# Row products moved to the convolutions' PSUM buffer, and a PReLU's negative part made by GpSimd

## The diff under test

The row products are written to `conv_ps` instead of `ln2_ps`, after the 1x1 convolution has been read (`z2`), and the next 3x3 convolution waits until they have been read (`rw`). TensorE transposes `xm` before the row products instead of after them. ScalarE evicts the products (`agg`, `rw`) after `xt1` instead of before its first standard deviation. The negative part of the first PReLU, `neg1`, is made by GpSimd instead of VectorE, directly before the addition that uses it.

```diff
@@ gpsimd
             def body(k, at, turn):
                 if there(k, 2):
+                    after(pool, S["z1"], k - 1)
+                    pool.sem_inc(S["still"], 1)
+                    pool.tensor_scalar(neg1[:, :], z1[:, :], 0.0, excess_slope1, ALU.min, ALU.mult).then_inc(S["neg1"], 1)
                     after(pool, S["neg1"], k - 1)
@@ tensor
                     after(pe, S["sg1"], k - 1)
                     after(pe, S["z1"], k - 2)
                     after(pe, S["z2"], k - 3)
+                    after(pe, S["rw"], k - 5)
...
                     last.then_inc(S["conv2"], 1)
+                if there(k, 4):
+                    after(pe, S["xm"], k - 3)
+                    after(pe, S["tn"], k - 4)
+                    turned(ln2_ps[:, :], xm[:, at % 2, :], S["xT2"])
                 if there(k, 5):
                     after(pe, S["tn"], k - 4)
+                    after(pe, S["z2"], k - 2)
+                    after(pe, S["rw"], k - 5)
                     for j in range(BLK):
-                        last = pe.matmul(ln2_ps[:, j*ROW:(j+1)*ROW], tn[:, (at - 5) % 2, j*P:(j+1)*P], wg[:, :], start=True, stop=True)
+                        last = pe.matmul(conv_ps[:, j*ROW:(j+1)*ROW], tn[:, (at - 5) % 2, j*P:(j+1)*P], wg[:, :], start=True, stop=True)
                     last.then_inc(S["rows"], 1)
-                if there(k, 4):
-                    after(pe, S["xm"], k - 3)
-                    after(pe, S["rw"], k - 4)
-                    turned(ln2_ps[:, :], xm[:, at % 2, :], S["xT2"])
@@ vector
-                    after(v, S["z1"], k - 1)
-
-                    v.tensor_scalar(neg1[:, :], z1[:, :], 0.0, excess_slope1, ALU.min, ALU.mult).then_inc(S["neg1"], 1)
@@ scalar
-                if there(k, 5):
-                    q = (at - 5) % 2
-                    after(act, S["rows"], k - 4)
-                    need(act, S["str%d" % q], stored(at, turn, 5))
-
-                    act.activation(agg[...], ln2_ps[...], ACT.Identity)
-                    act.activation(rw[...], ln2_ps[...], ACT.Identity).then_inc(S["rw"], 1)
                 if there(k, 0):
                     one = normal(xt1, ...)
                     next(one)
...
                 if there(k, 0):
                     next(one, None)
+                if there(k, 5):
+                    q = (at - 5) % 2
+                    after(act, S["rows"], k - 4)
+                    need(act, S["str%d" % q], stored(at, turn, 5))
+
+                    act.activation(agg[...], conv_ps[...], ACT.Identity)
+                    act.activation(rw[...], conv_ps[...], ACT.Identity).then_inc(S["rw"], 1)
                 if there(k, 4):
                     two = normal(xt2, ...)
```

More of the change, by code:

```diff
@@ L401, in body @@
                     act.activation(xn[:, p, :], ln1_ps[:, p, :], ACT.Identity, bias=shift[:, 0:1]).then_inc(S["xn"], 1)
-                if there(k, 5):
-                    q = (at - 5) % 2
-                    after(act, S["rows"], k - 4)
-                    need(act, S["str%d" % q], stored(at, turn, 5))
-                    act.activation(agg[:, bass.ds((k - 5) * BLK, BLK), :], ln2_ps[:, 0:BLK*ROW].rearrange("p (b r) -> p b r", r=ROW)[:, :, 0:16], ACT.Identity)
-                    act.activation(rw[:, q, :, :], ln2_ps[:, 0:BLK*ROW].rearrange("p (b r) -> p b r", r=ROW), ACT.Identity).then_inc(S["rw"], 1)
                 if there(k, 0):
@@ L418, in body @@
                     next(one, None)
+                if there(k, 5):
+                    q = (at - 5) % 2
+                    after(act, S["rows"], k - 4)
+                    need(act, S["str%d" % q], stored(at, turn, 5))
+                    act.activation(agg[:, bass.ds((k - 5) * BLK, BLK), :], conv_ps[:, 0:BLK*ROW].rearrange("p (b r) -> p b r", r=ROW)[:, :, 0:16], ACT.Identity)
+                    act.activation(rw[:, q, :, :], conv_ps[:, 0:BLK*ROW].rearrange("p (b r) -> p b r", r=ROW), ACT.Identity).then_inc(S["rw"], 1)
                 if there(k, 4):
```

## The computation

```python
x = x + _L0_conv_ref(_ln_c(x), ...)     # first part
t = _to_tokens(x)
t = t + _L0_ffn_ref(_ln_t(t), ...)      # attention and experts, begins with x_flat @ W_gat

def _L0_conv_ref(x, ...):
    out1 = _binact(x + _cb(b11))
    out1 = _conv(out1, _binweight(w1), 1, gr1)       # 3x3
    out1 = _bn(out1, g1m, be1m, m1m, v1m)
    out1 = out1 + x + _cb(b12)
    out1 = jnp.where(out1 > 0, out1, _cb(a1) * out1) + _cb(b13)   # first PReLU
    out2 = _binact(out1 + _cb(b21))
    out2 = _conv(out2, _binweight(w2), 1, gr2)       # 1x1
    out2 = _bn(out2, g2m, be2m, m2m, v2m)
    out2 = out2 + out1 + _cb(b22)
    return jnp.where(out2 > 0, out2, _cb(a2) * out2) + _cb(b23)   # second PReLU
```

## Where the time went without the edit

| what | value |
|---|---|
| median of 3 runs | 8242.69 us (8241.07 to 8252.06) |
| the profiled execution: time, span | 8248.96 us, 8247.2 us |
| TensorE, VectorE, ScalarE, GpSimd busy between 150 and 850 us (700 us) | 604.9, 596.8, 549.4, 386.0 us |
| granted TensorE clock, 150 to 850 us; 850 to 940 us (the last rounds) | 0.87; 0.72 |
| VectorE `m_neg` L338, one instruction | 1687 ns |
| GpSimd L198 `m_out`, L203 `m_xin`, L208 `m_xm`, one | 2353, 2844, 2365 ns |
| TensorE waits for ScalarE's `m_rw` ahead of L225, 150 to 850 us | 43.2 us in 51 waits |

### One profiled run, no edit

How to read it: one execution, slowest core, us unless ns; L and a number is a source line. 1 busy time by engine, 2 the same in 40 slices (tenths; PEclk the granted TensorE clock), 3 DMA queues, 4 the chain that set the end, 5 groups by cost and what they waited for, 6 DMA issues and landing times. The chain is left out here.

```text
span 8247.2 us, 54271 instructions
## 1 busy us (share of the span) xinstructions
PE 3295.9 (40%) x14835; PEld 2046.7 (25%) x14835; DVE 3596.0 (44%) x6923; ACT 1953.1 (24%) x3827; POOL 4930.8 (60%) x4845
## 2 busy tenths in 40 slices
PE   7888696999002221212222121222212222112079
PEld 4655474666000010101001010000101001001078
DVE  7888699999542221222212122221222222154265
ACT  6777453454001110111101111110111111001011
POOL 4555200000477777777777777777777777787642
PEclk8888798999555665656666565665656566556589
DMA  3444321222111111212212121221212112111267
GB/s 101 122 121 124 101 94 58 77 77 76 38 30 42 40 48 36 48 36 48 48 36 48 36 48 35 48 48 35 48 36 48 41 43 48 35 33 40 64 220 229
DMA packets 344318, 533.74 MB, mean 65 GB/s; under 512 B 159339, under 2 KB 235930, under 8 KB 319066
## 3 DMA queue, kind: packets, MB, share of 16 engines
q1 hardware_dynamic: 196210, 471.31, 16.6%
q0 software_dynamic: 147824, 59.44, 7.1%
HBM read 299.94 MB, written 230.45 MB: 64 GB/s over the span
## 5 line engine op out<-in xcount | busy, mean ns | idle before, releaser
L1136 POOL DMA_INDIRECT e_got<-rows,e_index x4352 | 4184.9, 962 | 1326.1 <-issue 1326.1
L1584 PE MATMUL ex_y_ps<-ex_hh,w_w 128*128 128x512 f32 x1024 | 635.1, 753 | 3790.0 <-ACT ex_hh L1602 3784.3
L1207 DVE TENSOR_TENSOR e_adv<-e_got,e_near 128x256 f32<-128x256 f32 x68 | 53.7, 789 | 3038.9 <-DMA e_got<-rows,e_index 2962.7
L1584 PEld LDWEIGHTS ex_y_ps<-ex_hh,w_w 128*128 128x128 f32 x1024 | 240.0, 244 | 4146.0 <-ACT ex_hh L1602 3837.3
L1151 ACT ACTIVATE e_index<-p_index 128x64 int32 (+1 forms) x68 | 17.3, 256 | 3889.7 <-DMA e_got<-rows,e_index 3889.7
L1566 PE MATMUL ex_hid_ps<-ex_tn,w_w 128*128 128x512 f32 x1024 | 593.5, 710 | 225.0 <-DMA ex_tn<-norm 225.0
L505 PEld LDWEIGHTS o_y_ps<-w_w,o_hh 128*128 128x128 f32 x4096 | 536.5, 192 | 257.8 <-issue 236.5
L660 POOL DMA_DIRECT2D keys<-s_upper x1 | 0.8, 779 | 990.3 <-DVEq L776 990.3
L505 PE MATMUL o_y_ps<-w_w,o_hh 128*128 128x128 f32 x4096 | 541.4, 275 | 16.8 <-ACT o_hh L525 16.8
L491 PE MATMUL o_hid_ps<-o_tn,w_w 128*128 128x512 f32 x1024 | 525.8, 595 | 3.1 <-DMA o_tn<-norm 3.1
L1619 DVE SCALAR_TENSOR_TENSOR ex_z<-ex_y_ps,w_b,ex_gate 128x512 f32<-128x512 f32 x192 | 144.2, 751 | 718.7 <-PE ex_y_ps L1584 718.7
(11 more groups left out here) (370 smaller groups left out, 5961.7 us busy)
## 6 DMA issues: line engine op xcount, KB each, us to landing
e_got<-rows,e_index POOLq DMA_INDIRECT x4352, 2.4
kept<-o_kept SPq DMA_DIRECT2D x64, 1024.0 KB, 4.4
ex_gate<-gate SPq DMA_DIRECT2D x64, 1024.0 KB, 6.5
c_kept<-kept SPq DMA_DIRECT2D x64, 1024.0 KB, 5.6
sums<-e_out SPq DMA_DIRECT2D x68, 768.0 KB, 3.5
m_xin<-in_x_dram SPq DMA_DIRECT2D x64, 512.0 KB, 4.7
mid<-m_xm SPq DMA_DIRECT2D x64, 512.0 KB, 2.9
norm<-m_tn SPq DMA_DIRECT2D x64, 512.0 KB, 4.9
```

What stands on the lines that cost most here:

```text
L1136: pool.indirect_dma_start(got[:, at % 2, c, :], None, rows_d, bass.IndirectOffsetOnAxis(ap=index[:, at % 2, c:c+1], axis=0)).then_inc(S["g ...
L1584: last = pe.matmul(self.y_ps[:, :], self.weights.w2[:, e, f, :], self.hh[:, e % 2 * HID + f, :], start=(f == 0), stop=(f == HID - 1))
```

## Expected

The prediction took a data loop through the mixer's 3x3 convolution, not a full engine, as the bound. 4.3 us later less 0.8 gives 3.5, plus 1.3 for the clock 4.8 us a round, 290 us: 8530 us, range 8430 to 8620.

## On the chip

New time over old: 1.024, so slower.

| kernel | median | against the kernel before, same chip |
|---|---|---|
| before | 8243.57 us (8 runs) | |
| changed | 8443.24 us (8 runs, 8440.17 to 8444.34) | 1.024 [1.0229, 1.0251] |

What follows compares the result with a forecast made beforehand.

Steps and rivals of the forecast that it cites:

- Direction and place: Mixer round: the next 3x3 convolution waits for `rw`, starting 4.3 us later; net 3.5 us a round, 210 us slower.
- TensorE's wait of 0.81 us for `xt2`: TensorE in the mixer round: this wait goes, so about 0.8 us of the 4.3 us comes back.
- The 60 rounds: Mixer: one steady round per image, about 60, by which the cost of a round is multiplied.
- the row products hide behind `neg2` and `xt1`: TensorE in the mixer round: the row products, 1.96 us, add nothing, hidden behind ScalarE's `neg2` and `xt1`.
- The negative part: Mixer: 1.60 us leaves VectorE with little gain, as `tn` waits for `xt2`; GpSimd gets about 2.8 us and has room.
- The loop named at the start: Old 13.7 us mixer round: closes through 3x3 convolution, eviction, `tn`, row products, their eviction, transposition of `xm`, next convolution.
- The clock term: 3x3 convolution on TensorE: more idling lowers the clock, up to 2 us more; 1.3 us a round taken as estimate.
- The rival: Mixer: `rw` doesn't hold the next convolution; 2.4 us less a round, 145 us, 8100 us; faster by over 0.2%: 0.04.

## Looking back

### Why the prediction was right, and what it mis-sized

**Main cause.** The row products had been put into the PSUM buffer of the convolutions, so the next 3x3 convolution waits until ScalarE has read them (its instruction `rw`). ScalarE reads them only behind `neg2` and the eight activations of `xt1`, and `neg2` waits for `z2`, late in VectorE's order. The kernel took 8443.24 us against 8243.57: a steady round went from 13.7 to 17.04 us, and by the traces the stage behind the mixer's 64 images begins 189.8 us later. With this half of the change alone it took 8442.16 us (before on that chip: 8250.69); with the whole change but `rw` moved ahead of `xt1` on ScalarE 8384.23 us; with `z2` moved ahead of the moments on VectorE and `neg2` and `rw` ahead of `xt1`'s deviation as well 8263.71 us.

**Direction and place, right.** The prediction laid the new order over the old times: `z2` ends, `neg2`, `xt1`, `rw`, and only then the convolution, 4.3 us later than before, of which TensorE's wait of 0.81 us for `xt2` comes back. That gave 3.5 us a round and 210 us. Measured are 17.04 - 13.7 = 3.3 us a round and 200 us. The 60 rounds were a round figure: the trace has 59 with 198 us more, the last four rounds, in which the pipeline drains, are 11.5 us shorter, and 5.6 us lie behind the mixer, with no cause found. It also said that the row products hide behind `neg2` and `xt1`; in the trace they end at 619.19 and are read at 620.61.

**The negative part, right.** The prediction said that VectorE's 1.6 us bring little, as `tn` waits for the transposed `xt2` anyway, and that GpSimd has room. With that half alone the kernel took 8250.13 us against 8250.69, and VectorE waited 1.5 us more for the transposition in each round. One size was off: it counted 2.8 us for the operation on GpSimd, from its neighbour with one operation; min and mult together took 3.71 us. GpSimd is busy 461 us / 41 = 11.2 us of each 17.0 us round, and the difference cost nothing here.

**The loop named at the start, wrong.** The prediction said that the old round closes through the 3x3 convolution, `tn`, the row products, their eviction and the transposition of `xm`. On TensorE that way had 0.8 us to spare, its wait for `xt2`. Over VectorE (`z1`, the negative part, `tn`) it had no gap in the round read, but when the negative part left VectorE the kernel kept its time, so it was not what held the round. The loop that did was `tn`, moments, `z2`, `neg2`, `xt1`, deviation, `xt2`, its transposition, `tn` (506.51 to 520.11, 13.60 us); neither the negative part nor the wait of 0.85 us for `rw` ahead of the transposition of `xm` lay on it. The sum came out nearly whole because the 0.81 us was counted back.

**The clock term, mis-sized.** The prediction put 1.3 us a round, 80 of the forecast 290 us, on the convolution running longer at the low level (0.43 us a matmul), since TensorE idles more ahead of it. The granted clock over 150 to 850 us did fall from 0.87 to 0.80, but the convolution took 5.87 us in the round read, against the 5.71 us that the prediction started from: 0.16 us of the 1.3. By the mean of the stretch (busy time of the convolution by rounds) it is 240.1 / 41 = 5.86 us after and 264.6 / 51 = 5.19 us before, 0.67 us. The mean clock of a stretch did not tell how one operation fares: the transpositions of `xm` even ran faster, 276 ns each against 361. Without the term the forecast would have been 8453 us, 10 us above the measured time; with it, it was 8530, 87 us above, and the measured 8443 lay near the low end of the range, 8430 to 8620. It lies inside only because the range reached below the sum without the clock term; that is luck, not a hit of the 8530.

**The rival, fallen.** The other side (8100 us) needed `rw` not to hold the convolution. The trace shows TensorE waiting for it ahead of all 41 convolutions between 150 and 850 us, 81.8 us in all.

### What to carry to other kernels

When a result moves into a buffer that another step reuses, its reader joins the path of that step: look where that reader stands in its engine's order, and what stands ahead of it, before counting the wait that was saved. Laying the new order over the old timestamps gave the cost of a round to within 5% (3.5 us against a mean of 3.36); an extra charge for the clock, taken from another stretch, spoiled it. Follow one loop until it has no gap before saying what bounds a round: work taken from an engine that fills 85% of its time gave nothing here, as that loop ran past it.

### What the runs showed of the hardware that was not expected

Two short VectorE instructions stood still behind a GpSimd instruction: the negative part and `nb`, a product of 8 columns. Both read SBUF alone. Before the change the negative part on VectorE took 1.69 us in the mean (86.0 us for 51), while GpSimd's `xm` addition was under way as it began: in the round read it ran from 518.57 to 520.17, and the addition ended at 519.61. With nothing on GpSimd at that time, in the changed kernel with the negative part put back on VectorE, the same instruction took 0.76 us. In the changed kernel `nb`, 0.17 us elsewhere, shows the same, and ends just as GpSimd's `out1` addition has:

```profile
615.45 2.35 POOL L201 TENSOR_TENSOR m_out<-m_neg,m_z 128x1024 f32<-128x1024 f32 x1
...
616.86 0.97 DVE L333 SCALAR_TENSOR_TENSOR m_nb<-m_mv,m_rs 128x8 f32<-128x8 f32 x1
...
617.75 1.67 DVE L318 BATCH_NORM_STATS2 m_stats<-m_ln_ps 128x6 f32<-128x128 f32 x8
617.79 2.85 POOL L206 TENSOR_SCALAR m_xin<-m_xin,m_der 128x1024 f32<-128x1024 f32 x1
```

617.83 is 0.03 us behind the addition's end at 617.80. `nb` took 0.56 us in the mean of the changed kernel's stretch and 0.17 before, where GpSimd's `out1` was over by then; here `neg2` ended at 617.90 and hid it. `z2`, which has one input in PSUM, took 1.25 us under the same addition (from 615.47), as it did before the change.

The Trainium skill, page "SBUF — State Buffer", section "Who interferes with whom", says that a VectorE instruction with two SBUF inputs contends with a GpSimd instruction that reads SBUF. The rows on `nb` and GpSimd's addition agree. Of VectorE's 2-port modes, which a `tensor_scalar` can enter, the same section of the Trainium skill says that whoever issues first has the shared ports and that the other "fully blocks". The negative part is such an instruction and waited; no run here shows its mode.

GpSimd's `tensor_scalar` on `xin` reads SBUF as well, and it held `nb` only in its first 1.12 us. In the changed kernel with `z2`, `neg2` and `rw` moved early it began at 617.11 and `nb` ran from 617.20 to 618.23; in all 16 such rounds of the stretch `nb` ended 1.71 to 1.73 us ahead of the end of GpSimd's instruction. Begun later, `nb` was not held: in the kernel before it took 0.17 us from 525.06 with that instruction under way from 522.58 to 525.42. For that later part the measurement decides against a hold over the whole instruction.
